# Row numbers read from SBUF, counted waits, three one-hot buffers, and 17 more tile gathers taken off GpSimd in a three-layer relational GNN

## The diff under test

- `raw_src`, the source numbers as loaded at the start with a tile's 128 numbers on one partition, stays in SBUF for the whole kernel. SyncE, ScalarE and VectorE load row numbers into registers from it; the small DMAs that brought each tile's numbers to partition 0, and the waits for them, go.
- There are three one-hot buffers in place of two. TensorE says that a one-hot and a ring slot have been read, on matmuls of the next group; ScalarE did that before, after its wait for the sums.
- Pairs of semaphores that were taken and given back become counters: an engine waits for a count that grows over the layer and is set back at its end.
- The type products of a pair of groups are issued a slot later, and VectorE adds them four slots behind (LAG) where it was two.
- More tiles are built by column copies. ScalarE spreads a tile over 6 slots where it was 8 in the first layer (33 tiles for 24), VectorE over 16 and 8 slots where it was 24 and 9 (12 tiles for 8; 24 tiles for 22). With SyncE's 13, that is 58 and 76 tiles a layer off GpSimd for 45 and 74.

```diff
 FREES = 2
+HOTS = 3
+LAG = 4
-COLUMNS = {"act": (GT - 2, (8, 5)), "dve": (GT - 3, (24, 9))}
+COLUMNS = {"act": (GT - 2, (6, 5)), "dve": (GT - 3, (16, 8))}
-TURN_1, LAND_1, USE_1 = 4, 6, 10
+TURN_1, LAND_1, USE_1 = 5, 8, 12
...
-        onehot = sb("onehot", [P, 2, GT, KEYS], F32)
+        onehot = sb("onehot", [P, HOTS, GT, KEYS], F32)
...
+        def numbers_of(tile, e, n):
+            return raw_src[tile % P:tile % P + 1, tile // P, e:e + n]
...
     # SyncE, gather_rows
-                        sp.wait_ge(sync_idx_in[b], idx_now)
...
-                            node = load_value(sp, row_idx[0:1, b, e:e + LOADS], 0, N - 1,
+                            node = load_value(sp, numbers_of(tile, e, LOADS), 0, N - 1,
...
     # VectorE, weigh
-                b, col = q % 2, q * GT + t
+                b, col = q % HOTS, q * GT + t
+                if t == 0 and q >= HOTS:
+                    dve.wait_ge(onehots_read, q - HOTS + 1)
...
     # ScalarE, copy_columns
                 for e in columns:
-                    if e == 0:
-                        act.wait_ge(act_idx_in[b], act.snap(idx_of[b]))
-                        act.sem_inc(act_step, 1)
-                        take(act, act_step)
                     if e % reads == 0:
-                        sources[:] = columns_at(act, act_row_idx[0:1, b, e:e + reads])
+                        sources[:] = columns_at(act, numbers_of(tile, e, reads))
                     ins = nc.scalar.copy(act_cols[:, b, e:e + 1], sources[e % reads])
...
     # ScalarE, evacuate
-                take(act, a_full[a])
-                act.sem_inc(oh_free[a], 1)
-                act.sem_inc(ring_free[q % FREES], 1)
-                if any(OWNERS[kind].get((q + G) * GT + t) == "sync" for t in range(GT)):
-                    act.sem_inc(sync_slot_free, 1)
-                if q % 2 == 0:
-                    take(act, sums_free[b])
+                act.wait_ge(summed, q + 1)
...
     # TensorE, sum_edges
-                take(pe, oh_full[b])
-                if b == 0:
-                    take(pe, a_free)
+                pe.wait_ge(weighed, q + 1)
+                if q >= 2:
+                    pe.wait_ge(sums_in, q - 1)
...
                     ins = nc.tensor.matmul(ps_a[b][:, t * KEYS:(t + 1) * KEYS], ring[:, q % G, t, :],
-                                           onehot[:, b, t, :], start=True, stop=True)
-                ins.then_inc(a_full[b], 1)
+                                           onehot[:, q % HOTS, t, :], start=True, stop=True)
+                    if q >= 1 and t < GT - 1:
+                        read_before(q, kind, t, ins)
+                ins.then_inc(summed, 1)
+
+            def read_before(q, kind, t, ins):
+                if t == 0:
+                    ins.then_inc(onehots_read, 1)
+                if t == 1:
+                    ins.then_inc(ring_free[(q - 1) % FREES], 1)
+                if t == 2 and any(OWNERS[kind].get((q - 1 + G) * GT + i) == "sync" for i in range(GT)):
+                    ins.then_inc(sync_slot_free, 1)
...
     # TensorE, the loop over slots q
-                        elif q % 2 == 1:
-                            apply_types(q // 2, kind)
+                        elif q % 2 == 0 and 2 <= q < NQ - 2:
+                            apply_types(q // 2 - 1, kind)
```

More of the change, by code:

```diff
@@ L157, in rgcn @@
         passes = sb("passes", [1, 4], I32)
-        row_idx = sb("row_idx", [1, 2, P], I32)
-        act_row_idx = sb("act_row_idx", [1, 2, P], I32)
+        raw_src = sb("raw_src", [P, RAW, P], I32)
         act_cols = sb("act_cols", [D, 2, P], F32)
-        dve_row_idx = sb("dve_row_idx", [1, 2, P], I32)
         dve_cols = sb("dve_cols", [D, 2, P], F32)
         ring = sb("ring", [P, G, GT, D], F32)
-        onehot = sb("onehot", [P, 2, GT, KEYS], F32)
+        onehot = sb("onehot", [P, HOTS, GT, KEYS], F32)
         oh_cell = sb("oh_cell", [P, 2, CELLS, GT], BF16)
@@ L190, in rgcn @@
             iota_i = sb_early("iota_i", [P, P], I32)
-            raw_src = sb_early("raw_src", [P, RAW, P], I32)
             raw_dst = sb_early("raw_dst", [P, RAW, P], I32)
@@ L276, in rgcn @@
         sync_step = sem("sync_step")
-        sync_idx_in = pair("sync_idx_in")
         sync_rows_in = pair("sync_rows_in")
-        act_idx_in = pair("act_idx_in")
         act_cols_ready = sem("act_cols_ready")
@@ L282, in rgcn @@
         act_cols_in = sem("act_cols_in")
-        dve_idx_in = pair("dve_idx_in")
         dve_cols_ready = sem("dve_cols_ready")
@@ L290, in rgcn @@
         block_free = [sem(f"block_free{i}") for i in range(BANKS)]
[L291 to L296, removed]
+        weighed = sem("weighed")
+        onehots_read = sem("onehots_read")
+        summed = sem("summed")
+        sums_in = sem("sums_in")
+        applied = sem("applied")
         added = sem("added")
-        o_full = pair("o_full")
-        o_free = pair("o_free")
         r_full_act = pair("r_full_act")
@@ L399, in load_weights @@
                 sp.sem_inc(w_ready, 1)
-            idx_of = [sp.alloc_register(f"sync_idx_done{b}") for b in range(2)]
             rows_of = [sp.alloc_register(f"sync_rows_done{b}") for b in range(2)]
-            for reg in idx_of + rows_of:
+            for reg in rows_of:
                 sp.reg_mov(reg, 0)
[L406 to L409, removed]
+            sp.wait_ge(src_in, 16 * 3)
             def gather_rows(source, kind):
@@ L414, in gather_rows @@
                     take(sp, sync_pass_open)
-                    row_numbers(tiles[0], 0)
                     for n, tile in enumerate(tiles):
                         b, q, t = n % 2, tile // GT % G, tile % GT
-                        if n + 1 < len(tiles):
-                            row_numbers(tiles[n + 1], (n + 1) % 2)
-                        rows_before, idx_now = sp.snap(rows_of[b]), sp.snap(idx_of[b])
+                        rows_before = sp.snap(rows_of[b])
                         sp.reg_add(rows_of[b], rows_of[b], P * 16)
@@ L424, in gather_rows @@
                             sp.wait_ge(sync_rows_in[b], rows_before)
-                        sp.wait_ge(sync_idx_in[b], idx_now)
-                        sp.sem_inc(sync_step, 1)
-                        take(sp, sync_step)
+                            sp.sem_inc(sync_step, 1)
+                            take(sp, sync_step)
                         if tile >= G * GT:
@@ L728, in weigh @@
                 if t + 1 == GT:
-                    ins.then_inc(oh_full[b], 1)
+                    ins.then_inc(weighed, 1)
             def add_out(windows, q, t):
@@ L739, in _, with copy_columns @@
             sources = []
-            def copy_columns(n, columns):
+            def copy_columns(n, tile, columns):
                 b, reads = n % 2, READS["dve"]
                 for e in columns:
-                    if e == 0:
[L746 to L749, removed]
                     if e % reads == 0:
-                        sources[:] = columns_at(dve, dve_row_idx[0:1, b, e:e + reads])
+                        sources[:] = columns_at(dve, numbers_of(tile, e, reads))
                     ins = nc.vector.tensor_copy(dve_cols[:, b, e:e + 1], sources[e % reads])
@@ L756, in land_columns @@
             def land_columns(n, tile):
-                take(dve, dve_cols_turned)
+                dve.wait_ge(dve_cols_turned, n + 1)
                 nc.vector.tensor_copy(ring[:, tile // GT % G, tile % GT, :], turned_cols("dve", n, 1))\
                   .then_inc(dve_cols_in, 1)
-            idx_of = [dve.alloc_register(f"dve_idx_done{b}") for b in range(2)]
-            for reg in idx_of:
-                dve.reg_mov(reg, 0)
             windows = []
@@ L777, in slot @@
                         which_bucket(lo, hi)
-                if 2 <= q < NQ + 2:
-                    if q % 2 == 0:
-                        windows[:] = [out_t[:, bass.ds(start, WIN)] for start in load_bases(dve, (q - 2) * GT, 2 * GT)]
+                done = q - LAG
+                if done >= 0:
+                    if done % 2 == 0:
+                        windows[:] = [out_t[:, bass.ds(start, WIN)] for start in load_bases(dve, done * GT, 2 * GT)]
                         for window in windows:
                             dve.lower_ap(window)
[L783 to L790, removed]
+                    here = windows[done % 2 * GT:(done % 2 + 1) * GT]
+                    if done % 2 == 0 or done == NQ - 1:
+                        dve.wait_ge(applied, done // 2 + 1 + (done == NQ - 1))
                 for t in range(GT):
@@ L793, in slot @@
                         weigh(q + 2, t)
-                    if q >= 2:
-                        add_out(here, q - 2, t)
+                    if done >= 0:
+                        add_out(here, done, t)
                     if look and t == 1:
@@ L799, in slot @@
                                 nc.vector.tensor_copy(ring[:, tile // GT % G, tile % GT, :],
```

(77 more changed lines are left out.)

## The computation

```python
def _rgcn_layer(x, src, dst, edge_type, W, W_root, b):
    out = x @ W_root + b
    x_src = x[src]
    for r in range(R):                                   # R = 8
        mask = (edge_type == r).astype(x.dtype)
        agg = segment_sum(x_src * mask[:, None], dst, num_segments=n)
        cnt = segment_sum(mask, dst, num_segments=n)
        out = out + (agg / maximum(cnt, 1.0)[:, None]) @ W[r]
    return out

h = x
for i in range(3):
    h = _rgcn_layer(h, src, dst, edge_type, Ws[i], W_roots[i], bs[i])
    if i < 2:
        h = relu(h)
return layernorm(x + h)
```

## Where the time went without the edit

| what | value |
|---|---|
| time, median of 3 runs | 3008.66 us (3004.59 to 3009.03) |
| profiled execution: its own time, its span | 3002.83 us, 3001.0 us |
| mean granted TensorE clock, as a share of full speed | 0.808 |
| busy: PE, DVE, ACT, POOL | 2000.6, 1571.1, 1827.2, 2196.2 us |
| first layer: first and last gather of GpSimd start at | 15.3 and 1011.8 us |
| tiles off GpSimd, a layer (first; second and third) | 45; 74 |
| of these ACT's | 24; 39 |
| of these DVE's | 8; 22 |
| of these SyncE's | 13; 13 |

### Its profile

The page is one execution under the profiler, slowest core; times in us unless marked ns, Lnnn a source line. Parts: engine busy times, 40 slices in busy tenths (PEclk is TensorE's granted clock), DMA queues, the critical chain, the costliest instruction groups (busy, mean ns, idle before and its releaser), DMA issues. The chain is left out here.

```text
span 3001.0 us, 92645 instructions
## 1 busy us (share of the span) xinstructions
PE 2000.6 (67%) x12798; PEld 1812.3 (60%) x12798; DVE 1571.1 (52%) x12509; ACT 1827.2 (61%) x14142; POOL 2196.2 (73%) x2318
## 2 busy tenths in 40 slices
PE   7887877777777566656566556666666666666656
PEld 5577766666666455555566556545655555555556
DVE  6555555555444345555555555535555555555554
ACT  2266666666554266666666666626766666666653
POOL 6777777777777577777777777757777777777773
PEclk7588899999888787778777777778777777778878
DMA  3111111111111311111111111131111111111132
GB/s 107 52 55 55 56 56 56 55 56 56 55 56 54 87 55 56 55 56 55 56 56 55 56 55 56 55 88 56 56 56 55 56 55 56 55 55 55 55 98 67
DMA packets 113862, 178.74 MB, mean 60 GB/s; under 512 B 43242, under 2 KB 73336, under 8 KB 113256
## 3 DMA queue, kind: packets, MB, share of 16 engines
q0 software_dynamic: 73696, 151.08, 17.7%
q1 hardware_dynamic: 39252, 21.65, 2.6%
q10 hardware_dynamic: 308, 0.08, 0.0%
HBM read 163.03 MB, written 9.60 MB: 58 GB/s over the span
## 5 line engine op out<-in xcount | busy, mean ns | idle before, releaser
L503 POOL DMA_INDIRECT ring<-node_table,src_t x1516 | 1435.7, 947 | 509.7 <-issue 337.4
L1014 ACT COPY act_cols<-h_t 128x1 f32 x13056 | 1322.8, 188 | 556.6 <-issue 550.4
L1315 PE MATMUL ps_a<-onehot,ring 128*128 128x128 f32 x4992 | 862.3, 326 | 916.3 <-DMA ring<-node_table,src_t 534.8
L1315 PEld LDWEIGHTS ps_a<-onehot,ring 128*128 128x128 f32 x4992 | 741.0, 228 | 1004.8 <-DMA ring<-node_table,src_t 552.5
L725 DVE TENSOR_SCALAR onehot<-iota,key,weight 128x128 f32<-128x128 f32 x2496 | 850.1, 357 | 481.6 <-DVEq L312 480.2
L503 POOL DMA_INDIRECT ring<-in_x,src_t x787 | 757.4, 962 | 251.6 <-issue 182.1
L1331 PE MATMUL ps_o<-sums,w_rel 128*128 128x128 f32 x4944 | 851.9, 346 | 2.2 <-PEq L312 2.2
L752 DVE COPY dve_cols<-h_t 128x1 f32 x6656 | 488.7, 146 | 688.7 <-issue 650.4
L1331 PEld LDWEIGHTS ps_o<-sums,w_rel 128*128 128x128 f32 x4944 | 833.4, 263 | 3.0 <-issue 2.8
L1043 ACT COPY sums<-ps_a 128x512 f32<-128x512 f32 x624 | 360.8, 578 | 302.1 <-ACTq L312 298.9
L737 DVE TENSOR_TENSOR out_t<-out_t,ps_o 128x16 f32 x2496 | 430.0, 172 | 29.4 <-DVEq L312 27.9
(11 more groups left out here) (157 smaller groups left out, 622.0 us busy)
## 6 DMA issues: line engine op xcount, KB each, us to landing
ring<-node_table SPq DMA_DIRECT2D x3328, 0.5 KB
ring<-in_x SPq DMA_DIRECT2D x1664, 0.5 KB
ring<-node_table,src_t POOLq DMA_INDIRECT x1516
ring<-in_x,src_t POOLq DMA_INDIRECT x787
node_table<-ring SPq DMA_DIRECT2D x24, 256.0 KB
out_rows<-ring SPq DMA_DIRECT2D x12, 256.0 KB
act_row_idx<-in_src ACTq DMA_DIRECT2D x102, 0.5 KB
w_rel<-in_L_gnn_Ws SPq DMA_DIRECT2D x3, 512.0 KB
```

The lines of the kernel that those rows point to most:

```text
L503: nc.gpsimd.indirect_dma_start(out=ring[:, q % G, t, :], out_offset=None, in_=source, in_offset=bass.IndirectOffsetOnAxis(ap=src_t[:, q * ...
L1014: ins = nc.scalar.copy(act_cols[:, b, e:e + 1], sources[e % reads])
L1315: ins = nc.tensor.matmul(ps_a[b][:, t * KEYS:(t + 1) * KEYS], ring[:, q % G, t, :], onehot[:, b, t, :], start=True, stop=True)
```

## A guess before measuring

GpSimd's chain of gathers, one every 1.25 us, was taken as the bound: 16 us in the first layer plus 5 us in the others, 21 us, less 5 us for ScalarE, gave 2992 us, 8 times in 10 from 2980 to 3020.

## On the chip

Faster: a run takes 0.55% less time than it did.

The changed kernel takes 2991.55 us (median of 4 runs, 2990.18 to 2992.19) against 3008.85 us for the kernel before in the same comparison. The ratio is 0.9945 with a 95% interval of 0.9928 to 0.9962: 0.55% faster, some 17 us.

A forecast was written before the change was run, and what follows sets the result against it.

The forecast's parts named there:

- The sum: GpSimd's gathers in all layers: 13 fewer in the first, 2 in each other, 16 + 5 = 21 us at 1.25 us each.
- The 5 us taken off for ScalarE: Allowance out of the 21 us for where ScalarE, copying more columns, doesn't keep up with the gathers.
- The ends of the layers: About 25 us between a layer's last gather and the next layer's first; same type products and additions, so no gain counted.
- The pace of the first layer: First-layer slots: 3.85 + 0.78 - 0.5 = 4.1 us each, so ScalarE just about keeps up with the gathers.
- 3.85 us a group: Starting pace of the first layer's sums near 150 us, ring full: 26 groups per 100 us, faster than the gathers.
- The columns: ScalarE's first-layer copies: 21.3 columns a slot for 16, at 0.146 us each, add 0.78 us a slot.
- the wait ahead of the turned cells: ScalarE's first-layer wait of 0.70 us a slot; the looser order may give it back, not all; 0.5 us counted.
- Nothing for the semaphores taken away: Semaphores removed by the change: no gain counted, since GpSimd keeps its own.
- the looser order: Looser order of the engines' work: may give back ScalarE's 0.70 us wait a slot, though not all.
- The way to a slower kernel: ScalarE's wait not given back: 4.4 us slots, first layer ending some 50 us after its gathers, about 3040 us; slower 0.21.

## Afterwards

### Why the prediction was right in its sum, and where its terms were off

**The main cause.** The kernel is faster because GpSimd has 17 fewer indirect gathers to issue, at 1.25 us each, on the chain that sets the end of every layer. With the new order (all of the change but its tile counts) and the old tile counts the kernel took 3009.81 us against 3010.03 for the kernel before (ratio 1.0002, 0.9993 to 1.0012); with the new counts added 2991.55 us (0.9945). It is the new order that lets the other engines carry the tiles that GpSimd gave up: with the old order and the new counts the kernel took 3078.26 us (ratio 1.0222). With the new counts, the counted waits and little else of the new order it took 2997.12 us (0.9941), so the counted waits are most likely what matters in it.

**The sum was right.** The prediction took 13 gathers off the first layer and 2 off each of the others, 21 us at 1.25 us each, less 5 us for where ScalarE would not keep up, and gave 2992 us. The medians came out 17 us apart. In the profiled executions the layers' gathers became 12.6, 2.5 and 2.7 us shorter, 17.8 us. The 5 us taken off for ScalarE are not found at ScalarE, since the last group's sum still waited for its DMA; that a like amount was lost elsewhere is luck. In this pair of executions the first layer should have given 16 us; its 774 gathers took 967 ns on average where the 787 before took 962, and 774 x 5 ns = 3.9 us of it went there:

```profile
L503 POOL DMA_INDIRECT ring<-in_x,src_t x787 | 757.4, 962 | 251.6 <-issue 182.1
...
L491 POOL DMA_INDIRECT ring<-in_x,src_t x774 | 748.6, 967 | 247.8 <-issue 175.7
```

The lines are GpSimd's group of the first layer on the pages before and after: count, busy time, mean ns, idle time. One pair does not settle where the loss fell, though. The profiled execution before was 6 us under its median, and in all ten other profiled executions, with either count and either order, this mean was 967 to 974 ns. The ends of the layers, in which the prediction counted nothing, grew as well in this pair, by 0.3, 4.3 and 1.9 us; the last section says what was seen there.

The Trainium skill, "DMA: Bandwidth & Descriptors", section "SWDGE vs HWDGE vs iDMA", says that GpSimd computes the descriptors of the DMAs it issues in software. The trace agrees with a price for each gather that the rest of the kernel hardly moves: the mean in the second and third layers is 947 ns before and after, and 947 to 950 ns in all eleven profiled executions.

**The pace of the first layer came out right by luck: two terms were too large, one up and one down.** The prediction said 4.1 us a group with the new columns, just within what the gathers allow; 4.08 were measured from 300 to 900 us, and the sums drew level with the gathers only near the layer's end. But its terms were mis-sized. It started from 3.85 us a group, added the columns and took off a wait that the new order would give back. The columns were to add 0.78 us to ScalarE's slot, 5.3 more at 0.146 us each; from 300 to 900 us they added 0.28 us, because the idle time among them fell, from 110.3 us for 2320 columns to 72.4 us for 3118, while the busy time of one stayed at 0.1 us. A price with idle time in it was multiplied as if it were all work. And the wait ahead of the turned cells was to give back about 0.5 us; it gave back 0.18. With these two sizes the sum gives 3.95 us and not 4.08, and part of the rest is its start: 3.85 us was read from one stretch of 100 us. From 300 to 700 us, where both kernels still work off a full ring, the kernel before copied out 102 groups, 3.92 us each, and the changed one 100, 4.00 us each.

**"Nothing for the semaphores taken away" was right alone and wrong together.** The prediction counted nothing for them since GpSimd keeps its own, and let "the looser order" help ScalarE a little. At the old tile counts the order and the counters are indeed worth nothing together (ratio 1.0002). With the new counts they decide the sign: 1.0222 without them, 0.9945 with them. Nor was the looser order the helper that the prediction had in mind. With the type products put back a slot earlier the ratio was 0.9931, with two one-hot buffers 0.9926, with ScalarE's and VectorE's row numbers by DMA again 0.9932, with ScalarE releasing the buffers 0.9956, and with all of these taken back at once, so that little but the counted waits and SyncE's row numbers from SBUF was left, still 0.9941 (0.9920 to 0.9962). No run had the new order and the new counts without the counted waits.

**The way to a slower kernel was the right one, priced too low.** The prediction had it as ScalarE's wait not given back, slots of 4.4 us, a first layer that ends some 50 us after its gathers, and 3040 us. The old order with the new counts did nearly that, 4.48 us a group in the first layer, but took 3078 us, since the prediction had priced the first layer alone. In that run GpSimd stood idle 76.0 us ahead of the second layer and 45.8 ahead of the third, where it had been 24.6 and 23.3, and the end behind the last gather took 62.0 us for 43.8: 51 + 22 + 18 us. The prediction had followed ScalarE through the first layer and had not asked whether VectorE could carry its 2 further tiles in the second and third.

**What stays open** is how a credit that is taken and given back costs more than a counted wait. The kernel with the old order and the new counts ran 95931 instructions, the one with the new counts, the counted waits and little else 92864, with the same numbers of matmuls, copies, vector operations and gathers, so some 3070 instructions of the kind that is not counted as busy went, most of them for semaphores and registers. Their number alone is not it: four more semaphore instructions a group on ScalarE, 2496 in all, left the ratio at 0.9940. The Trainium skill, "Advanced Engine Details and Errata", section "Sequencer Loop", says that an engine instruction is pushed into a queue and waits there for its semaphores, while a control instruction is executed in the sequencer's own microcode. No run here shows whether that makes a credit dearer than a count.

One part can be read from the traces. With the credits, VectorE waits at the end of every second group until its own additions are written, and then gives the product buffer back; with the counts TensorE waits for the additions itself. Two of VectorE's column copies in the second layer, old order and new counts, the first without that wait ahead of it and the second with it:

```profile
1504.05 1.06 DVE L752 COPY dve_cols<-h_t 128x1 f32 x16 [1.56 <-issue]
...
1508.46 1.06 DVE L752 COPY dve_cols<-h_t 128x1 f32 x16 [2.00 <-issue]
```

From 1300 to 1900 us the medians of this idle time are 1.56 and 1.99 us; with the counted waits and little else of the new order both are 1.56. That is 0.43 us a pair of groups, so 104 pairs make some 45 us a layer at most, an estimate from these medians; the second and third layers ended 22 and 18 us later. The wait was not taken out by itself, so it is a likely part of the cause and not a shown one.

### What to carry to other kernels

When one engine's chain of equal, serial instructions ends every stage last, the time falls by at most their number times their pitch (17 of 21 us here), as long as the engines that take over the work stay inside the pace; so find first how much of the stage those engines may still use, in every stage and not only in the one that changes most. A change of synchronisation that is worth nothing by itself (ratio 1.0002) can be what makes a second change pay: try the two alone and together before either is dropped. And a price read as busy plus idle time holds at the old rate only: split off the idle part before you multiply it.

### What the runs showed of the hardware

TensorE's clock reached into the ends of the layers. Below are two stretches behind the last gather of the second layer, before and after (length, then busy time and count of PE, PEld, DVE, ACT and POOL, then granted clock, DMA share, GB/s).

```profile
1990.00:1997.00 7.00, 4.40 (x32) 4.32 (x33) 2.83 (x10) 1.46 (x3) 0.00 (x0) 0.89 0.00 0
```

```profile
1975.00:1985.00 10.00, 7.21 (x33) 6.76 (x33) 2.46 (x7) 1.18 (x2) 0.00 (x0) 0.50 0.00 0
```

And the last sums and the last type products of that layer, before (L1315, L1347) and after (L1252, L1292):

```profile
1988.47 1.16 PE L1315 MATMUL ps_a<-onehot,ring 128*128 128x128 f32 x8 [0.20 <-DMA ring<-node_table,src_t]
...
1990.78 1.97 PE L1347 MATMUL ps_o<-sums,w_rel 128*128 128x64 f32 x16 [1.15 <-PEq L312]
```

```profile
1973.67 2.08 PE L1252 MATMUL ps_a<-onehot,ring 128*128 128x128 f32 x8 [1.53 <-DMA ring<-node_table,src_t]
...
1976.42 3.68 PE L1292 MATMUL ps_o<-sums,w_rel 128*128 128x64 f32 x16 [0.68 <-ACT sums L993]
```

In the changed kernel's profiled execution the granted clock was 0.50 there, its lower level of 1.2 GHz, after TensorE had waited 1.53 us for the last gather's DMA; the last type products took 3.68 us where they took 1.97. The gap between these layers is 4.3 us longer than before in that execution. This goes with the later type products, though not every time. In the profiled executions of the six kernels that issue them a slot later, one each, the last products of a layer took 2.87 to 3.68 us at 9 of 18 ends of layers and 2.00 us at the others; in the five kernels that issue them as before they took 1.97 to 2.00 us at all 15. At 8 of the 9 slow ends TensorE had waited 0.86 to 1.53 us for a gather's DMA ahead of the last sums. That wait is not enough by itself: the first layer of the changed kernel ended with one of 1.30 us and products of 2.00 us. What it costs in the median is not shown: with the products a slot earlier the ratio was 0.9931 against 0.9945, with intervals that overlap.
